# Selective state space scan (2048 channels, 16 states) with layernorms and a ternary FFN: one scan instruction per pair of states, and three orders moved

## The chip, the cores and the metric

One Trainium2 chip, 8 cores, one sequence of the batch of 8 on each core; the cores do not talk to each other. The metric is the device time in microseconds of the slowest core. The median of 3 runs of the kernel before is 1402.45 us (1402.38 to 1412.46).

## What is computed

Cut to what matters here; x has shape (8, 2048, 2048), that is batch, time l, channel d.

```python
x_dbl = einsum('bld,kd->blk', x, x_proj_w)            # 128 + 16 + 16 columns
delta = softplus(einsum('blr,dr->bld', x_dbl[..., :128], dt_proj_w) + dt_proj_b)
Bm, Cm = x_dbl[..., 128:144], x_dbl[..., 144:160]     # 16 states n
dae = exp(delta[..., None] * -exp(A_log))             # b, l, d, n
dbx = delta[..., None] * Bm[:, :, None, :] * x[..., None]
def step(state, inp):                                 # over l
    dae, dbx, c = inp
    state = dae * state + dbx
    return state, einsum('bdn,bn->bd', state, c)
y = scan(step, zeros) + x * D_param
x = layernorm(x + y)
out = einsum('bln,nk->blk', x, weight) * scale        # the FFN, then two rescalings by its norm
...
x = layernorm(x + out)
```

## The kernel before, in words

**Layout and stages.** Channels lie on partitions, 128 at a time (16 channel tiles), time on the free axis, cut in 4 chunks c of 512. A step k is one pair p of states (8 pairs, NP) of one channel tile j of one chunk; STEPS = 128 steps make a chunk, NK = 512 steps all of them, and st is the step within its chunk. Every engine runs its own program, a loop over k written out by hand, and semaphores tie the programs together. There is no planner: what an engine does at a step, and in which order, is the order of the code.

**One step.** TensorE makes u*B for both states (`tensor_b`, L638): four matmuls with the transposed u (`uT`) as weights and a diagonal of B (`diagB`) as moving operand, 256 columns each, time and state interleaved, into one half of the PSUM tile `pa` (`ps_b`, two halves, so step k waits for the scan of step k-2). ScalarE makes the decays (`scalar_dae`, L802): two exponentials of 512 into one of three slots of `dae_x`. VectorE runs two scans of 512 (`vector_scan`, L1021), one for each state, from the state kept of the chunk before (`state`, from chunk 1 on; in chunk 0 from 0.0), into `h`, which has one slot for each p, so that step k waits for whoever reads the slot of step k-8. For six of eight p (GP) GpSimd multiplies `h` by C (`gpsimd_cmul`, L400, `g<-h,C_rep`), and TensorE sums `g` over the states (`tensor_y`, L604); for the other two (TP) the SyncE queue transposes `h` into `hT` (`sync_ht`, L278) and TensorE does it (`tensor_yt`, L621). Once for each channel tile, TensorE makes delta before the softplus (L587), ScalarE its exponential and logarithm (L793, L799), GpSimd u (`u_b`, L389), SyncE its transpose (`sync_ut`, L314), and ScalarE keeps the last column of `h` (`scalar_state`, L815, in two halves, all but the last chunk) and evacuates the result (`scalar_r`, L824).

**Beside it, the tokens of the chunk before** (steps st of chunk c work for c-1; those of the last chunk come after the last scan, in a fifth pass of the loop called the tail here). The FFN runs from st 16 on TensorE, 5 matmuls a step, 17 for each of its 16 column tiles kt (`tensor_ffn`, L689). Its weights come from DRAM into two slots `w_sl` (`sync_w`, L332: the load of kt waits until the matmuls of kt-2 are done). ScalarE evacuates each (`e_k`, L861) and SyncE transposes that into `eT` (L261). In `sync_tokens` (L251) the transpose of kt, which waits for ScalarE, stands ahead of the load of kt+2:

```python
if st == kt_done(kt):
    e.wait_ge(S["e_ev"], n + 1)
    e.dma_start_transpose(out=s.eT[...], in_=s.e_k[:, n % 2, :])
if st == (kt_done(kt - 2) if kt >= 2 else kt):
    s.sync_w(e, (c + 1) * NKT + kt)
```

Squares of rows follow on ScalarE (L874 at st 52 to 60, L883 at st 74 to 80), and from st 90 the second residual, in four blocks of 8 steps: ScalarE scales (L912), GpSimd adds (L514, `r_b<-eT,rT` by the profile's names), ScalarE squares, normalises (L945, L923 to L929, L935), SyncE stores.

**For the chunk after.** TensorE makes its B, C (st 90 to 93) and the low rank part of delta (st 106 to 109); ScalarE evacuates them at st 95 (L784) and 111 (L768), and SyncE spreads C over the partitions (`C_rep`, `sync_crep`, L303, at st 122 to 129), each load waiting for the last product that reads the old C. GpSimd builds the diagonals: `diagB` (L416) in the last 8 steps of a chunk, `diagC` (L428) at st 126 and 1; for chunk 0 VectorE builds them before the first scan.

## Time and profile before

| what | value |
|---|---|
| median of 3 runs | 1402.45 us |
| profiled execution, its own time | 1404.34 us |
| span of its slowest core (7) | 1402.7 us |
| spans of the other cores | 1394.2 to 1402.5 us |
| busy: VectorE, GpSimd, ScalarE, TensorE | 1234.8, 1027.4, 989.0, 965.8 us |
| first scan starts, last scan ends | 44.3 us, 1271.3 us |

The span is the time from the first to the last instruction of a core; 1.64 us of the execution's own time lie around it. Times are in microseconds from the start of the span. The rows further down are all of core 7 of that execution. In a row of instructions the two numbers ahead are start and duration, xN is how many were merged into one piece, and what stands in brackets is the idle time of that engine just before and who ended it.

### The profile page before, as it was taken

To read this page: it belongs to the slowest core of one execution; us is meant where nothing else is said; L and a number is where in the kernel's file an instruction comes from. 1 tells how busy PE (TensorE), PEld (TensorE's weight loads), DVE (VectorE), ACT (ScalarE), POOL (GpSimd) and SP (SyncE) were. 2 spreads that over 40 slices of the span, in tenths; PEclk is the share of its full clock that TensorE was granted. 3 is DMA by queue.
4 is the path that set the end of the run, shared out by engine and by line. 5 is a ranking of instruction groups with operands and counts; after the bars stand their busy time and mean duration, and the time that the engine had idled before them with its cause. 6 is when DMAs were issued, how large, how long until landed. Compare 5 with 4: busy or idle time off the path is not lost.

```text
span 1402.7 us, 21367 instructions; the slowest of 8 cores (1394.2 to 1402.7 us)
## 1 busy us (share of the span) xinstructions
PE 965.8 (69%) x5520; PEld 506.8 (36%) x5520; DVE 1234.8 (88%) x1121; ACT 989.0 (71%) x1625; POOL 1027.4 (73%) x624
## 2 busy tenths in 40 slices
PE   3465666666698876766788876666799876657660
PEld 0233344333344442333344443333344443333220
DVE  2999999999999999999898999999899999992014
ACT  2566666766676978997576978997677988981134
POOL 2588777879976777999986778999977778992000
PEclk9589778998999998787799997887799997789995
DMA  7477756653387742233588632333467531334733
GB/s 104 92 130 118 112 95 115 93 112 61 87 152 148 134 85 46 68 90 98 81 149 143 137 70 52 69 94 85 97 132 146 125 65 35 91 95 103 168 98 120
DMA packets 267750, 143.49 MB, mean 102 GB/s; under 512 B 243376, under 2 KB 251760, under 8 KB 265328
## 3 DMA queue, kind: packets, MB, share of 16 engines
q1 hardware_dynamic: 258384, 124.17, 41.7%
q0 software_dynamic: 9248, 17.96, 8.6%
q8 instruction: 49, 0.80, 0.3%
q14 instruction: 69, 0.57, 0.2%
HBM read 84.34 MB, written 25.23 MB: 78 GB/s over the span
## 4 chain that ended last, share of the span: by engine, by line
DVE 34%; issue 23%; ACT 15%; DMA 9%; POOL 7%; PE 7%; SPq 3%; DVEq 1%; ACTq 0%; POOLq 0%
DVE h L1036 32%; ACT dae_x L811 10%; DMA w_sl<-wbf 5%; POOL g L410 4%; PE pb L722 3%; PE pa L650 2%; POOL r_b L514 2%; DMA x_b<-xT 1%; SPq L261 1%; DMA hT<-h 1%; POOL diagB L421 1%; ACT e_k L861 1%; DVE diagB L421 1%; SPq L328 1%; ACT r_b L935 1%
## 5 line engine op out<-in xcount | busy, mean ns | idle before, releaser
L410 POOL TENSOR_TENSOR g<-h,C_rep 128x1024 bf16<-128x1024 bf16 x384 | 812.1, 2125 | 208.5 <-DVE h L1036 198.2
L1036 DVE TENSOR_TENSOR_SCAN h<-dae_x,state,pa 128x512 bf16<-128x512 f32 x768 | 903.3, 1262 | 25.2 <-PE pa L650 15.6
L811 ACT ACTIVATE dae_x<-delta,c_A 128x512 f32<-128x512 bf16 x1024 | 679.8, 715 | 278.6 <-DVE h L1036 277.4
L650 PE MATMUL pa<-diagB,uT 128*128 128x256 bf16 x2048 | 363.8, 308 | 291.9 <-DVE h L1036 282.5
L650 PEld LDWEIGHTS pa<-diagB,uT 128*128 128x128 bf16 x2048 | 190.7, 106 | 521.8 <-issue 477.2
L722 PE MATMUL pb<-r_b,w_sl 128*128 128x512 bf16 x1024 | 260.5, 385 | 48.9 <-DMA w_sl<-wbf 48.5
L1036 DVE TENSOR_TENSOR_SCAN h<-dae_x,pa 128x512 bf16<-128x512 f32 x256 | 286.6, 1197 | 4.8 <-PE pa L650 4.3
L613 PE MATMUL pb<-g,eye_b 128*128 128x512 bf16 x384 | 171.1, 446 | 7.8 <-ACT r_b L831 4.2
L615 PE MATMUL pb<-g,eye_b 128*128 128x512 bf16 x384 | 168.7, 439 | 0.0
L722 PEld LDWEIGHTS pb<-r_b,w_sl 128*128 128x128 bf16 x1024 | 97.8, 99 | 168.9 <-issue 71.2
L632 PE MATMUL pb<-diagC,hT 128*128 128x128 bf16 x1024 | 92.8, 243 | 8.7 <-DMA hT<-h 8.7
L397 POOL TENSOR_TENSOR u_b<-delta,x_b 128x512 bf16<-128x512 bf16 x64 | 75.9, 1186 | 25.1 <-ACT delta L799 25.1
L632 PEld LDWEIGHTS pb<-diagC,hT 128*128 128x128 bf16 x1024 | 81.0, 111 | 34.8 <-issue 23.3
L861 ACT ACTIVATE e_k<-pb,c_scl 128x512 bf16<-128x512 f32 x64 | 43.2, 675 | 60.0 <-PE pb L722 60.0
L455 DVE TENSOR_SCALAR tok<-tok 128x4 f32<-128x4 f32 x1 | 0.2, 171 | 59.8 <-ACT r_b L874 59.8
L613 PEld LDWEIGHTS pb<-g,eye_b 128*128 128x128 bf16 x384 | 42.2, 110 | 23.1 <-issue 13.5
L514 POOL TENSOR_TENSOR r_b<-eT,rT 128x2048 f32<-128x2048 bf16 x12 | 48.8, 4066 | 1.0 <-ACT eT L912 0.9
L615 PEld LDWEIGHTS pb<-g,eye_b 128*128 128x128 bf16 x384 | 42.7, 111 | 9.3
L421 POOL TENSOR_TENSOR diagB<-eye_b,bcT 128x1024 bf16<-128x1024 bf16 x24 | 45.5, 1908 | 0.0
L831 ACT ACTIVATE r_b<-pb 128x512 bf16<-128x512 f32 x64 | 36.9, 577 | 10.7 <-PE pb L618 10.7
L793 ACT ACTIVATE delta<-pb,c_dtb 128x512 bf16<-128x512 f32 x64 | 42.8, 669 | 0.6 <-PE pb L587 0.6
L587 PE MATMUL pb<-du_b,c_dtw 128*128 128x512 bf16 x64 | 28.4, 446 | 17.0 <-ACT du_b L768 8.1
(120 smaller groups left out, 531.6 us busy)
## 6 DMA issues: line engine op xcount, KB each, us to landing
w_sl<-wbf SPq DMA_DIRECT2D x80, 512.0 KB, 4.3
out<-r_b SPq DMA_DIRECT2D x13, 1024.0 KB, 4.2
x_b<-xT POOLq DMA_DIRECT2D x16, 512.0 KB, 8.0
wbf<-wsw POOLq DMA_DIRECT2D x16, 512.0 KB, 6.4
C_rep<-bcscr SPq DMA_DIRECT2D x24, 256.0 KB, 3.8
hT<-h SPq DMA_TRANSPOSE x128, 3.3
out<-diagB SPq DMA_DIRECT2D x2, 1024.0 KB, 5.5
uT<-u_b SPq DMA_TRANSPOSE x64, 2.5
```

The costliest lines, as they stand in the source:

```text
L397: e.tensor_tensor(s.u_b[:, j % 2, :], s.delta[:, j % 3, :], s.x_slot(j), ALU.mult).then_inc(S["u"], 1)
L410: e.tensor_tensor(s.g[:, g % NG, :, :], s.h[:, p, :, :], s.C_rep[:, GP.index(p), :, :], ALU.mult).then_inc(S["cmul"], 1)
L421: e.tensor_tensor(s.diagB[:, p, :, :, :], s.eye_b[:].unsqueeze(1).unsqueeze(3).broadcast_to([128, NTB, 128, 2]), s.bcT[:, :, 2 * p:2 * p + ...
L514: e.tensor_tensor(s.r2_b[:], s.eT[:, tb, :], s.rT[:, tb, :], ALU.add).then_inc(S["r2"], 1)
L613: e.matmul(s.ps_y, s.eye_b[:], s.g[:, g % NG, 0, :], start=(p == 0), stop=False)
L615: e.matmul(s.ps_y, s.eye_b[:], s.g[:, g % NG, 1, :], start=False, stop=False).then_inc(S["y_mm"], 1)
L632: mm = e.matmul(s.ps_y[:, tb * 128:(tb + 1) * 128], s.hT[:, w, n * NTB + tb, :], s.diagC[:, w, tb, n, :], start=False, stop=False, skip_gr ...
L650: mm = e.matmul(out[:, tb * 256:(tb + 1) * 256], s.uT[:, j % 3, tb, :], s.diagB[:, p, tb, :, :].rearrange("p t n -> p (t n)"), start=True, ...
L722: mm = e.matmul(s.ps_f(g), s.w_sl[:, g % 2, i - 1, :], s.r_b[:, ((c - 1) * NDT + i - 1) % NR, :], start=False, stop=(i == NDT))
L811: ac = e.activation(s.dae_x[:, k % 3, i, :], s.delta[:, j % 3, :], AF.Exp, scale=s.c_A[:, n:n + 1])
L861: act(s.e_k[:, n % 2, :], s.ps_f(n), AF.Copy, scale=s.c_scl[:, kt:kt + 1]).then_inc(S["e_ev"], 1)
L1036: sc = e.tensor_tensor_scan(s.h[:, p, i, :], s.dae_x[:, k % 3, i, :], s.ps_b[:, k % 2, :, i], init, ALU.mult, ALU.add)
```

## The change

**Scan.** `vector_scan` issues one scan of 1024 elements for a pair where it issued two of 512. The decays of the two states lie side by side, and so do the two parts of u*B, for which `diagB`, and the half of `ps_b`, change from time by state to state by time. The scan starts from the kept value of the first state. For the second one the decay at its first time step is 0 (column 0 of the second part of each slot of `dae_x`, written once by VectorE; ScalarE writes columns 1 to 511 only), and what the kept value would have given, exp(delta*A) at the first time step times the kept value, is added to u*B by TensorE.

**TensorE.** `tensor_b` issues eight matmuls of 128 columns where it issued four of 256, and from chunk 1 on, after the first pair of them, one of a single column that adds `carry` through the unit matrix.

**Carry.** Once for each channel tile of chunks 1 to 3, two tiles ahead: ScalarE copies the first column of delta and makes 8 exponentials of it (`scalar_first`, at p = 3, the second instruction waiting for the first and for GpSimd's previous carry), and GpSimd multiplies them by the kept states (`gpsimd_carry`, at p = 6, behind the product of p = 5).

**Orders.** The load of `w_sl` for kt+2 stands ahead of the wait for `e_k` of kt on the SyncE queue. The loads of `C_rep` come four steps later (st 126 to 133). ScalarE evacuates B, C and the low rank part of delta one step earlier (st 94 and 110).

```diff
@@ diagB and its PSUM tile: state by time
-            s.diagB = sb("diagB", [128, NP, NTB, 128, 2], BF16)
+            s.diagB = sb("diagB", [128, NP, NTB, 2, 128], BF16)
...
-            s.ps_b = pa[:].rearrange("p (k t n) -> p k t n", k=2, n=2)
+            s.ps_b = pa[:].rearrange("p (k n t) -> p k n t", k=2, n=2)
@@ sync_program
-            if c + 1 < NCH and st - (STEPS - 6) in GP:
-                s.sync_crep(e, c + 1, st - (STEPS - 6))
-            if 1 <= c < NCH and st + 6 in GP:
-                s.sync_crep(e, c, st + 6)
+            if c + 1 < NCH and st - (STEPS - 2) in GP:
+                s.sync_crep(e, c + 1, st - (STEPS - 2))
+            if 1 <= c < NCH and st + 2 in GP:
+                s.sync_crep(e, c, st + 2)
@@ sync_tokens
+        for kt in range(NKT):
+            if st == (kt_done(kt - 2) if kt >= 2 else kt):
+                s.sync_w(e, (c + 1) * NKT + kt)
         for kt in range(NKT):
             if st == kt_done(kt):
...
-            if st == (kt_done(kt - 2) if kt >= 2 else kt):
-                s.sync_w(e, (c + 1) * NKT + kt)
@@ gpsimd_program
+            if p == 6 and NDT <= j + 2 < NJ:
+                s.gpsimd_carry(e, j + 2)
...
+    def gpsimd_carry(s, e, j):
+        S = s.sem
+        e.wait_ge(S["a0"], j - NDT + 1)
+        e.wait_ge(S["st_ev"], (j - NDT) * 2 + 2)
+        if j - NDT >= 3:
+            e.wait_ge(S["b_mm"], (j - 2) * NP)
+        e.tensor_tensor(
+            s.carry[:, j % 3, :], s.a0_f[:],
+            s.state[:, j % NDT, :].rearrange("p (q n) -> p q n", n=2)[
+                :, :, 1], ALU.mult).then_inc(S["carry"], 1)
@@ tensor_b
         for tb in range(NTB):
-            mm = e.matmul(
-                out[:, tb * 256:(tb + 1) * 256], s.uT[:, j % 3, tb, :],
-                s.diagB[:, p, tb, :, :].rearrange("p t n -> p (t n)"),
-                start=True, stop=True, skip_group_check=True)
+            for n in range(2):
+                mm = e.matmul(
+                    s.ps_b[:, k % 2, n, tb * 128:(tb + 1) * 128],
+                    s.uT[:, j % 3, tb, :], s.diagB[:, p, tb, n, :],
+                    start=True, stop=True, skip_group_check=True)
+            if tb == 0 and c > 0:
+                if p == 0:
+                    e.wait_ge(S["carry"], j - NDT + 1)
+                e.matmul(s.ps_b[:, k % 2, 1, 0:1], s.eye_b[:],
+                         s.carry[:, j % 3, p:p + 1], start=False, stop=True,
+                         skip_group_check=True)
@@ scalar_program
+            if p == 3 and NDT <= j + 2 < NJ:
+                s.scalar_first(e, j + 2)
...
-            if st == S_BC + 5 and c + 1 < NCH:
+            if st == S_BC + 4 and c + 1 < NCH:
                 s.scalar_bc(e, c + 1)
-            if st == S_DU + 5 and c + 1 < NCH:
+            if st == S_DU + 4 and c + 1 < NCH:
@@ scalar_dae, scalar_first
-        for i in range(2):
-            n = j % NDT * NST + 2 * p + i
-            ac = e.activation(s.dae_x[:, k % 3, i, :], s.delta[:, j % 3, :],
-                              AF.Exp, scale=s.c_A[:, n:n + 1])
+        n = j % NDT * NST + 2 * p
+        e.activation(s.dae_x[:, k % 3, 0, :], s.delta[:, j % 3, :], AF.Exp,
+                     scale=s.c_A[:, n:n + 1])
+        e.activation(s.dae_x[:, k % 3, 1, 1:TL], s.delta[:, j % 3, 1:TL],
+                     AF.Exp, scale=s.c_A[:, n + 1:n + 2]
+                     ).then_inc(S["dae"], 1)
+
+    def scalar_first(s, e, j):
...
+        e.wait_ge(S["sp_ln"], j + 1)
+        if n > 0:
+            e.wait_ge(S["a0"], n)
+        e.activation(s.d0_f[:], s.delta[:, j % 3, 0:1], AF.Copy
+                     ).then_inc(S["d0"], 1)
+        e.wait_ge(S["d0"], n + 1)
+        if n > 0:
+            e.wait_ge(S["carry"], n)
+        e.activation(s.a0_f[:], a_odd, AF.Exp, scale=s.d0_f[:, 0:1]
+                     ).then_inc(S["a0"], 1)
@@ vector_scan
-        for i in range(2):
-            n = 2 * p + i
-            init = s.state[:, j % NDT, n:n + 1] if c > 0 else 0.0
-            sc = e.tensor_tensor_scan(
-                s.h[:, p, i, :], s.dae_x[:, k % 3, i, :],
-                s.ps_b[:, k % 2, :, i], init, ALU.mult, ALU.add)
-        sc.then_inc(S["scan"], 1)
+        n = 2 * p
+        init = s.state[:, j % NDT, n:n + 1] if c > 0 else 0.0
+        e.tensor_tensor_scan(
+            s.h[:, p, :, :].rearrange("p n t -> p (n t)"),
+            s.dae_x[:, k % 3, :, :].rearrange("p n t -> p (n t)"),
+            s.ps_b[:, k % 2, :, :].rearrange("p n t -> p (n t)"),
+            init, ALU.mult, ALU.add).then_inc(S["scan"], 1)
```

## Rows read from the trace of the kernel before

**Rows 1.** The page's groups by form: count, busy us, mean ns, idle before, releasers.

```profile
L1036 DVE TENSOR_TENSOR_SCAN h<-dae_x,state,pa 128x512 bf16<-128x512 f32 x768 | 903.3, 1262 | 25.2 <-PE pa L650 15.6 <-DMA hT<-h 6.7 <-POOL g L410 2.0
L811 ACT ACTIVATE dae_x<-delta,c_A 128x512 f32<-128x512 bf16 x1024 | 679.8, 715 | 278.6 <-DVE h L1036 277.4
L1036 DVE TENSOR_TENSOR_SCAN h<-dae_x,pa 128x512 bf16<-128x512 f32 x256 | 286.6, 1197 | 4.8 <-PE pa L650 4.3
```

**Rows 2.** Timeline of VectorE, a run of chunk 0 and one of chunk 3.

```profile
313.60 15.67 DVE L1036 TENSOR_TENSOR_SCAN h<-dae_x,pa 128x512 bf16<-128x512 f32 x14
...
1013.15 258.19 DVE L1036 TENSOR_TENSOR_SCAN h<-dae_x,state,pa 128x512 bf16<-128x512 f32 x220 [0.23 <-PE pa L650]
```

**Rows 3.** Groups by form: weight loads, small instructions, the diagonals on VectorE.

```profile
L650 PEld LDWEIGHTS pa<-diagB,uT 128*128 128x128 bf16 x2048 | 190.7, 106 | 521.8 <-issue 477.2
L421 DVE TENSOR_TENSOR diagB<-eye_b,bcT 128x1024 bf16<-128x1024 bf16 x8 | 11.1, 1454 | 12.6 <-DMA bcT<-bc 12.6
L433 DVE TENSOR_TENSOR diagC<-eye_b,bcT 128x1024 bf16<-128x1024 bf16 x2 | 2.4, 1214 | 0.0
L502 POOL TENSOR_TENSOR tok<-tok 128x1 f32<-128x1 f32 x12 | 2.3, 190 | 1.7
L954 DVE MEMSET sel_b<- 128x1 bf16 x1 | 0.1, 59 | 0.0
```

**Rows 4.** Timeline of VectorE in the tail: two tiny instructions in a row.

```profile
1370.70 0.16 DVE L477 TENSOR_SCALAR tok<-tok 128x4 f32<-128x4 f32 x1
1370.78 0.16 DVE L478 TENSOR_SCALAR tok<-tok 128x4 f32<-128x4 f32 x1
```

**Rows 5.** Timeline of TensorE in the FFN stretch of chunk 1.

```profile
446.44 0.60 PE L650 MATMUL pa<-diagB,uT 128*128 128x256 bf16 x4
446.87 0.61 PE L632 MATMUL pb<-diagC,hT 128*128 128x128 bf16 x8
447.31 0.38 PE L722 MATMUL pb<-r_b,w_sl 128*128 128x512 bf16 x1
```

**Rows 6.** Chain that ended last, in order of time: start, us, what; in the tail.

```profile
1282.18 0.08 PE pb L672 x4
1282.26 1.55 PE pb L722 x7
...
1284.77 1.18 SPq L261
...
1286.04 4.19 DMA w_sl<-wbf
...
1357.24 3.63 PE pb L722 x16
```

**Rows 7.** Timeline of ScalarE in the second residual of chunk 1.

```profile
599.69 2.00 ACT L912 ACTIVATE eT<-eT,tok 128x2048 bf16<-128x2048 bf16 x1
...
609.29 0.28 ACT L923 ACTIVATE tok<-tok 128x1 f32<-128x1 f32 x1
...
610.16 1.32 ACT L811 ACTIVATE dae_x<-delta,c_A 128x512 f32<-128x512 bf16 x2
...
619.22 2.00 ACT L912 ACTIVATE eT<-eT,tok 128x2048 bf16<-128x2048 bf16 x1
```

**Rows 8.** Timeline of GpSimd at the boundary of chunks 1 and 2.

```profile
621.51 4.07 POOL L514 TENSOR_TENSOR r_b<-eT,rT 128x2048 f32<-128x2048 bf16 x1 [0.53 <-ACT eT L912]
...
664.41 4.21 POOL L410 TENSOR_TENSOR g<-h,C_rep 128x1024 bf16<-128x1024 bf16 x2
```

**Rows 9.** Timeline of VectorE at that boundary.

```profile
666.78 4.90 DVE L1036 TENSOR_TENSOR_SCAN h<-dae_x,state,pa 128x512 bf16<-128x512 f32 x4 [1.27 <-POOL g L410]
675.06 14.16 DVE L1036 TENSOR_TENSOR_SCAN h<-dae_x,state,pa 128x512 bf16<-128x512 f32 x12 [3.38 <-DMA hT<-h]
```

**Rows 10.** Waits of the SyncE queue: us in total, times, longest.

```profile
SPq L308 <- POOL g L410: 60.1, 15, 5.4
```

**Rows 11.** Waits of TensorE in the FFN stretch of chunk 2: total, times, longest.

```profile
PE pb L722 <- DMA w_sl<-wbf: 8.3, 5, 3.6
```

More of the change, by code:

```diff
@@ L38 @@
     "mrow_mm", "ffn_mm",
-    "a_exp", "d1_add", "bc_ev", "du_ev", "sp_exp", "sp_ln", "dae", "st_ev",
+    "a_exp", "d1_add", "d0", "a0", "carry", "zero_col", "bc_ev", "du_ev", "sp_exp", "sp_ln", "dae", "st_ev",
     "r_ev", "mhi_ev", "mean_ev", "mrow_ev", "chi_ev", "cw_ev", "e_ev", "srr", "see", "see_v",
@@ L157, in build @@
             s.tok = sb("tok", [128, 37, NTB], F32)
+            s.d0_f = sb("d0_f", [128, 1], F32)
+            s.a0_f = sb("a0_f", [128, NP], F32)
+            s.carry = sb("carry", [128, 3, NP], BF16)
             s.x_b = sb("x_b", [128, 24, TL], BF16)
@@ L178, in build @@
             s.r2_b = sb("r2_b", [128, DM], F32)
-            late_a = s.diagB[:].rearrange("p k b t n -> p (k b t n)"
+            late_a = s.diagB[:].rearrange("p k b n t -> p (k b n t)"
                                           ).bitcast(F32)
@@ L422, in diag_b @@
             s.diagB[:, p, :, :, :],
-            s.eye_b[:].unsqueeze(1).unsqueeze(3).broadcast_to(
-                [128, NTB, 128, 2]),
-            s.bcT[:, :, 2 * p:2 * p + 2].unsqueeze(2).broadcast_to(
-                [128, NTB, 128, 2]), ALU.mult).then_inc(S["diag"], 1)
+            s.eye_b[:].unsqueeze(1).unsqueeze(2).broadcast_to(
+                [128, NTB, 2, 128]),
+            s.bcT[:, :, 2 * p:2 * p + 2].unsqueeze(3).broadcast_to(
+                [128, NTB, 2, 128]), ALU.mult).then_inc(S["diag"], 1)
     def diag_c(s, e, c, w):
@@ L647, in tensor_b @@
             e.wait_ge(S["scan"], k - 1)
-        out = s.ps_b[:, k % 2, :, :].rearrange("p t n -> p (t n)")
         for tb in range(NTB):
-            mm = e.matmul(
-                out[:, tb * 256:(tb + 1) * 256], s.uT[:, j % 3, tb, :],
-                s.diagB[:, p, tb, :, :].rearrange("p t n -> p (t n)"),
-                start=True, stop=True, skip_group_check=True)
-            if tb == NTB - 1:
-                mm.then_inc(S["b_mm"], 1)
+            for n in range(2):
[9 more added lines that the diff above has]
+                         skip_group_check=True)
+        mm.then_inc(S["b_mm"], 1)
     def tensor_misc(s, e, k, c, st):
@@ L952, in vector_program @@
         S = s.sem
+        e.memset(s.dae_x[:, :, 1, 0:1], 0.0).then_inc(S["zero_col"], 1)
         e.memset(s.avg_b[:], RD).then_inc(S["memsets"], 1)
@@ L1032, in vector_scan @@
         e.wait_ge(S["b_mm"], k + 1)
[L1033 to L1039 removed]
+        if k == 0:
+            e.wait_ge(S["zero_col"], 1)
+        n = 2 * p
[5 more added lines that the diff above has]
+            init, ALU.mult, ALU.add).then_inc(S["scan"], 1)
 _NC = None
```

5 lines of the change are left out of this document (4 added, 1 removed).

## The prediction

> **What bounds the kernel now.** I read the groups by form first: VectorE's scans are busy for 903.3 and 286.6 us, and the idle time ahead of them is 25.2 and 4.8 us in all [rows 1]. So from 44 to 1271 us VectorE sets the pace, and what has to be known is what a scan costs in a row of scans, not alone. That is in its timeline [rows 2]: 220 scans without a break take 258.19 us, so one follows the other after (258.19 - 1.26)/219 = 1.173 us in chunks 1 to 3; in chunk 0 it is (15.67 - 1.20)/13 = 1.113 us. A step is two of these, 2.346 us, and a channel tile of 8 steps takes 18.8 us. Next I read who waits for VectorE: ScalarE 277.4 us ahead of the decays [rows 1], so on the whole there is room beside the scans, but it is a mean. Stretch by stretch three places have none: ScalarE in the second residual [rows 7], GpSimd at the chunk boundary [rows 8], and the load of the FFN weights [rows 6, 11]. The last is the whole story of the tail after 1271 us, where VectorE has nothing to do.
>
> **The scan.** The work per element stays; one instruction of two goes. The fixed part of a scan has two pieces. A scan that starts from a kept state takes 1.173 us, one that starts from 0.0 takes 1.113 us at the same 512 elements [rows 2]: 0.06 us for fetching the start value, which is now fetched once. The rest of the fixed part no row shows by itself. It lies between nothing and 0.08 us, the distance of two tiny instructions in a row [rows 4]; a memset of one element takes 0.059 us [rows 3], and I take 0.05, a little under that. Gain per step: 0.05 us in chunk 0, 0.11 us after it; 128 x 0.05 + 384 x 0.11 = 6.4 + 42.2 = **48.6 us** where VectorE stays the bound (bounds 23.0 with nothing, 64.0 with 0.08). A step then takes 2.346 - 0.11 = 2.236 us and a tile 17.9 us. The Trainium skill (DVE: opcode table, instruction layouts, handler registers and perf-mode slots, section 6, Datapath and trigger behaviour) says that the scan runs at half throughput; with the 0.96 GHz of its page VectorE: DVE Perf Modes (Specifications) 512 elements would need an estimated 1.067 us, and 0.046 of the 1.113 us would be fixed. The sum would be 46.8 instead of 48.6; no row here tells the two apart.
>
> **TensorE.** Four matmuls of 256 columns take 446.87 - 446.44 = 0.43 us, eight of 128 with eight loads of weights take 447.31 - 446.87 = 0.44 us [rows 5]: the split costs 0.01 us a step. The single column is bounded by 0.02 (four of them in 0.08 us, [rows 6]) and 0.055 us (an eighth of 0.44); I take 0.05, since it loads its own weights. In the FFN stretch, the fullest one, a tile costs 8 x 0.43 + 2 x 0.44 for B and the transposed pairs, and 54 matmuls of 512 columns (12 for y, 2 single ones, 40 of the FFN) at twice 0.1075 = 0.215 us: 3.4 + 0.9 + 11.6 = 15.9 us. With 8 x 0.06 more it is 16.4 of the new 17.9 us, so the cover is there, but thin. The Trainium skill (TensorE: Matmul & The Clock Gate, Back-to-back issue gap) gives about 81 ns for a sustained matmul of 128 columns. The rows have 55, and by the page's figure TensorE would become the bound; that is a rival below.
>
> **ScalarE.** The decays keep their count and length to within one element in 512. New are two small dependent instructions for each of 46 tiles. Three such take 610.16 - 609.29 = 0.87 us [rows 7], so 0.29 each and 0.6 us a tile. Mostly they go into the 277.4 us of waiting. Not in the second residual: from one L912 to the next, 8 steps, ScalarE needs 619.22 - 599.69 = 19.5 us [rows 7] where VectorE needs 18.8; three slots of decays absorb the first excess. Other tiles there need about half a microsecond less, so I take 19.2 + 0.6 = 19.8 against 17.9. The first of four tiles uses up the lead, the fourth falls into the next part, two cost 2 us each: 4 us x 3 chunks = **12 us lost** (6 to 20). What VectorE gains there is given back. The wait for the previous carry holds ScalarE only if GpSimd is more than five steps behind, which happens at the boundary, where VectorE waits for GpSimd anyhow.
>
> **GpSimd at the boundary.** From 621.51 us, when ScalarE's last L912 lets it go, it works without a gap through products, diagonals and a carry up to the product that ends in the middle of the piece at 664.41 [rows 8]; the scan at 666.78 waits for that one [rows 9]. This is 45 us of GpSimd's own work, for 20 steps. A faster scan only waits longer there: 20 x 0.11 = 2.2 us of the gain are not had, and two carries, at 0.19 us [rows 3] and a wait around each, add 0.5. Twice (chunks 1 to 2 and 2 to 3; at the first boundary no residual goes ahead): **5.4 us lost** (2 to 8).
>
> **The queues.** After that wait VectorE stalls 3.38 us for `hT` [rows 9], since SyncE was held in the loads of `C_rep` by GpSimd's products, 60.1 us in all [rows 10], with the transposes of `h` and u queued behind it. Four steps later these products are nearly all done. All such waits are 6.7 us [rows 1], and I count **6.7 won**: GpSimd, which would be late next, has by then worked off its excess (below 6.7 if it has not; down to 3). Cost of the later load: a product could wait for its C; it has four steps, 9 us, for it. In the FFN stretches VectorE loses time because TensorE waits for `w_sl`, 8.3 us in chunk 2 alone, the longest 3.6 [rows 11]. The new order takes from the load the evacuation and the issue of the transpose: in the tail 1282.26 + 1.55 = 1283.8, when the matmuls end, to 1286.04, 2.2 us [rows 6]. That covers most of such waits; of the 15.6 us that VectorE waited for TensorE from chunk 1 on, which take in the stalls behind the late evacuations of B, C and delta [rows 1], I take **10 won** (4 to 13). The transposes moved behind the load have two column tiles of time before ScalarE needs the slot. GpSimd's queue of loads is not touched.
>
> **Before the first scan.** VectorE builds `diagB` in the layout that `diagC` has: 8 x (1.454 - 1.214) = **1.9 us won** [rows 3].
>
> **The tail.** Now the load for the third column tile starts 2.2 us after the matmuls of the first, takes 4.19 us, to 1290.2, and the last of fourteen ends at 1357.24 + 3.63 = 1360.9 us [rows 6]: 70.7 us, 10.1 for a pair, since the load for kt+2 waits for kt and two slots alternate. Without the 2.2 us a pair takes 4.2 + 3.6 and a few tenths of waking up, 8.2 us. SyncE also has to issue, for each column tile, one load and up to three transposes at 1.2 us, so about 4.2 us; I take 4.15 for one: 58 us, and the first starts 2.2 us earlier. 70.7 - 58 + 2.2 = 14.9; **14 won** (5 if denser loads slow each other down, 21 if only TensorE's 3.6 to 3.7 us counts).
>
> **Sum.** 48.6 - 12 - 5.4 + 6.7 + 10 + 1.9 + 14 = 63.8 us. Span 1402.7 - 63.8 = 1338.9; with the 1.6 us around it 1340.5, against its own 1404.3. The median lies 1.9 us below that execution, so the forecast is **1339 us**.
>
> **Rivals.**
> *The fixed part is small*: only the start value is saved, 23.0 us of 48.6. Then ScalarE's excess is smaller too (19.8 against 18.3, 8 us lost instead of 12) and the boundary costs 1.5 us less: 1339 + 25.6 - 5.5 = 1359. For it: no row shows the cost by itself. Against it: even a memset of one element takes 0.059 us. 0.13.
> *The page's 81 ns*: the group of B takes 8 x 0.081 + 0.05 = 0.70 us, a tile of the FFN stretch 15.9 + 8 x 0.27 = 18.1 instead of 17.9 us, so TensorE sets the pace and nothing is left to catch up with after a late load: 0.2 x 7 tiles x 3 = 4, and the 10 us of the queues are not had: 1353. Against it the 0.44 us [rows 5]. 0.06.
> *ScalarE and GpSimd are no bound*, their work slides into the gaps of neighbouring tiles: 17 us more, 1322. Against it the tile of 19.5 us. 0.04.
> *The tail stays bound by its loads* at 5 us won: 1348. 0.09.
> *Slower than before*: the loads of weights of neighbouring small matmuls don't hide. At 0.106 us each [rows 3] a group of nine takes 0.95 + 0.44 = 1.4 us, a tile of the FFN stretch 15.9 + 7.7 = 23.6 us where it was 18.8: 4.8 x 7 x 3 = 101 us more, less the some 45 us won elsewhere: 1458. It decides from 0.43 + 2.9/8 = 0.79 us a group. [Rows 5] speak against it: the loads of L632 hide. 0.02.
>
> **How the numbers follow.** The forecast has 0.66, with a range of its own of 1326 to 1352. The range of 1324 to 1362 takes in the small fixed part, the 81 ns and the slow tail, and leaves out the slower case, the case without a bound and the ends of several terms at once. Two kernels within 1% cannot be told apart here by a measurement of this length. Faster by over 1% (below 1388): 0.97; within 1%: 0.01; slower: 0.02.
>
> **What would show it.** A row of scans of chunk 3: distance 2.24 us (2.29 if the fixed part is small); the eight matmuls of B within 0.45 us; the waits of VectorE for `hT` gone, those for GpSimd at the boundary longer; VectorE idle in each of three second residuals by some 4 us, ended by ScalarE; the tail's column tiles 4.1 us apart. The prediction would be wrong by the scan if one of 1024 elements costs as much as two of 512, and by the stretches if a wait stands in the FFN stretch for something else than the weights.

## The result, and the profile after

The median of 4 runs is **1349.49 us** (1346.07 to 1350.49) where the kernel before took 1403.69 beside it: a ratio of 0.9597 (0.9554 to 0.964) from the single runs, faster; the two medians alone give 0.961. The forecast was 1339, its range 1324 to 1362. The profiled execution took 1349.57 us, its slowest core (2) has a span of 1348.0 us, the others 1333.7 to 1341.9. Which core is slowest changes from run to run. In some executions the cores of one die run at a lower granted clock and take some per cent longer; medians and ratios below leave these out, and the profile of c12, taken in such an execution, is read on cores 0 to 3 alone.

The groups by form of the kernel after (count, busy us, mean ns, idle before, releasers), against [rows 1]:

```profile
L1081 DVE TENSOR_TENSOR_SCAN h<-dae_x,state,pa 128x1024 bf16<-128x1024 f32 x384 | 863.6, 2323 | 27.8 <-ACT dae_x L837 13.8 <-PE pa L668 10.9 <-POOL g L428 2.5
L1081 DVE TENSOR_TENSOR_SCAN h<-dae_x,pa 128x1024 bf16<-128x1024 f32 x128 | 281.1, 2264 | 5.8 <-PE pa L668 5.1
```

VectorE's idle time did not shrink with the scans, 33.6 us where it was 30.0; it changed its names. `hT` (6.7 us) is gone, and ScalarE, which was in neither row, has 13.8 us, of which 3.2 are in truth GpSimd's (see the boundary below).

The timeline of VectorE after: a run of chunk 0, the start of the FFN stretches of chunks 1 and 2, the second residual and the boundary of chunks 1 and 2, and a run of chunk 3, against [rows 2, 9]:

```profile
83.39 15.35 DVE L1081 TENSOR_TENSOR_SCAN h<-dae_x,pa 128x1024 bf16<-128x1024 f32 x7
...
421.94 141.18 DVE L1081 TENSOR_TENSOR_SCAN h<-dae_x,state,pa 128x1024 bf16<-128x1024 f32 x63 [4.37 <-PE pa L668]
563.56 18.15 DVE L1081 TENSOR_TENSOR_SCAN h<-dae_x,state,pa 128x1024 bf16<-128x1024 f32 x8 [0.45 <-ACT dae_x L837]
582.56 15.92 DVE L1081 TENSOR_TENSOR_SCAN h<-dae_x,state,pa 128x1024 bf16<-128x1024 f32 x7 [0.84 <-ACT dae_x L837]
...
602.33 18.16 DVE L1081 TENSOR_TENSOR_SCAN h<-dae_x,state,pa 128x1024 bf16<-128x1024 f32 x8 [1.34 <-ACT dae_x L837]
621.61 26.96 DVE L1081 TENSOR_TENSOR_SCAN h<-dae_x,state,pa 128x1024 bf16<-128x1024 f32 x12 [1.12 <-ACT dae_x L837]
649.67 2.35 DVE L1081 TENSOR_TENSOR_SCAN h<-dae_x,state,pa 128x1024 bf16<-128x1024 f32 x1 [1.10 <-POOL g L428]
653.61 18.11 DVE L1081 TENSOR_TENSOR_SCAN h<-dae_x,state,pa 128x1024 bf16<-128x1024 f32 x8 [1.59 <-ACT dae_x L837]
...
705.30 157.21 DVE L1081 TENSOR_TENSOR_SCAN h<-dae_x,state,pa 128x1024 bf16<-128x1024 f32 x70 [3.06 <-PE pa L668]
...
979.06 197.24 DVE L1081 TENSOR_TENSOR_SCAN h<-dae_x,state,pa 128x1024 bf16<-128x1024 f32 x88 [0.49 <-PE pa L668]
```

A step of chunk 3 takes (197.24 - 2.32)/87 = 2.240 us, one of chunk 0 (15.35 - 2.26)/6 = 2.181. Between its waits each stretch runs without a break; the waits stand at the start of the FFN stretch, in the second residual and at the boundary.

ScalarE after, in the second residual of chunk 1 and at the boundary, against [rows 7], and the two products of GpSimd at that boundary:

```profile
566.94 1.99 ACT L955 ACTIVATE eT<-eT,tok 128x2048 bf16<-128x2048 bf16 x1
...
585.94 1.99 ACT L955 ACTIVATE eT<-eT,tok 128x2048 bf16<-128x2048 bf16 x1
...
592.67 1.91 ACT L988 ACTIVATE eT<-r_b 128x2048 bf16<-128x2048 f32 x1 [0.33 <-POOL r_b L532]
...
605.71 1.99 ACT L955 ACTIVATE eT<-eT,tok 128x2048 bf16<-128x2048 bf16 x1
...
652.11 0.72 ACT L835 ACTIVATE dae_x<-delta,c_A 128x512 f32<-128x512 bf16 x1 [2.12 <-DVE h L1081]
```

```profile
647.28 2.15 POOL L428 TENSOR_TENSOR g<-h,C_rep 128x1024 bf16<-128x1024 bf16 x1
...
651.22 2.15 POOL L428 TENSOR_TENSOR g<-h,C_rep 128x1024 bf16<-128x1024 bf16 x1
```

The scaling (L955, the old L912) comes every 19.0 and 19.77 us, and VectorE is held to it though its tile needs 17.9. One wait in that stretch is not ScalarE's own work: at 592.67 it waits for GpSimd's sum.

At the boundary the profile puts the wait of the scan at 653.61 down to ScalarE. Its decays had long been made: those of 652.11 begin when the scan of 649.67 ends (652.02), and with three slots of `dae_x` they are for the third scan after that one. What the scan waited for is GpSimd's product of eight steps earlier, which reads its slot of `h`: it ends at 651.22 + 2.15 = 653.37, 0.24 us ahead of the scan, as the product of 647.28 ends 0.24 us ahead of the scan at 649.67. So both waits of the boundary, 2.69 us, are GpSimd's.

TensorE after, the group of B and the next instruction in the FFN stretch of chunk 3, against [rows 5], and its waits for weights (total, times, longest), against 48.5 us in 31 before:

```profile
1046.45 0.27 PE L668 MATMUL pa<-diagB,uT 128*128 128x128 bf16 x2 [0.30 <-DVE h L1081]
1046.57 0.17 PE L675 MATMUL pa<-carry,eye_b 128*128 128x1 bf16 x1
1046.59 0.49 PE L668 MATMUL pa<-diagB,uT 128*128 128x128 bf16 x6
1046.92 0.38 PE L631 MATMUL pb<-g,eye_b 128*128 128x512 bf16 x1
```

```profile
PE pb L745 <- DMA w_sl<-wbf: 20.3, 15, 4.4
```

Eight matmuls and the single column take 1046.92 - 1046.45 = 0.47 us for 0.43 before, so the loads of weights hide; the rival with unhidden loads (from 0.79 us a group) is out, and so is the one with 81 ns a matmul (0.70).

The chain that ended last, in the tail, against [rows 6]:

```profile
1242.85 3.47 PE pb L745 x16
...
1246.46 0.70 ACT e_k L904
...
1247.22 1.20 SPq L267
...
1249.81 1.24 SPq L332
...
1251.14 4.13 DMA w_sl<-wbf
...
1255.40 3.63 PE pb L745 x16
1259.10 6.25 DMA w_sl<-wbf
...
1265.48 5.29 PE pb L745 x16
...
1303.95 3.47 PE pb L745 x16
```

The tail after the last scan takes 1348.0 - 1228.9 = 119.1 us where it was 131.4. Its weight loads still stand on the chain. At 1259.10 a load follows the matmuls at once, without the evacuation between. The load of 1251.14 does not: the SyncE queue, behind an evacuation, is issuing transposes (of `e_k`, L267, and of the last chunk's rows, L332) until then.

### The profile page after: what moved, and what is told of

The parts are those of the page before. It is cut to its first block, busy times and chain, and to the rows that moved or that the text cites. A ratio compares the mean times of both kernels' runs of the same rounds, so it can differ in the third digit from the quotient of the medians.

```text
span 1348.0 us, 26244 instructions; the slowest of 8 cores (1333.7 to 1348.0 us)
## 1 busy us (share of the span) xinstructions
PE 964.9 (72%) x7952; PEld 573.4 (43%) x7952; DVE 1189.6 (88%) x610; ACT 1000.8 (74%) x1721; POOL 1034.5 (77%) x672
## 3 DMA queue, kind: packets, MB, share of 16 engines
q8 instruction: 68, 1.11, 0.4%
## 4 chain that ended last, share of the span: by engine, by line
DVE 26%; issue 22%; ACT 19%; POOL 12%; PE 11%; DMA 6%; SPq 3%; ACTq 0%; DVEq 0%; POOLq 0%
DVE h L1081 24%; ACT dae_x L837 9%; POOL g L428 7%; ACT dae_x L835 5%; PE pb L745 5%; DMA w_sl<-wbf 4%; PE pa L668 2%; POOL diagB L439 2%; POOL r_b L532 2%; POOL u_b L403 1%; SPq L332 1%; DMA x_b<-xT 1%; PE pb L631 1%; PE pb L650 1%; PE pb L633 1%
## 5 line engine op out<-in xcount | busy, mean ns | idle before, releaser
L1081 DVE TENSOR_TENSOR_SCAN h<-dae_x,state,pa 128x1024 bf16<-128x1024 f32 x384 | 863.6, 2323 | 27.8 <-ACT dae_x L837 13.8
L668 PE MATMUL pa<-diagB,uT 128*128 128x128 bf16 x4096 | 371.4, 238 | 261.4 <-DVE h L1081 248.9
L835 ACT ACTIVATE dae_x<-delta,c_A 128x512 f32<-128x512 bf16 x512 | 367.3, 717 | 214.3 <-DVE h L1081 213.4
L668 PEld LDWEIGHTS pa<-diagB,uT 128*128 128x128 bf16 x4096 | 286.5, 106 | 452.2 <-issue 434.4
L837 ACT ACTIVATE dae_x<-delta,c_A 128x511 f32<-128x511 bf16 x512 | 361.9, 707 | 0.0
L1081 DVE TENSOR_TENSOR_SCAN h<-dae_x,pa 128x1024 bf16<-128x1024 f32 x128 | 281.1, 2264 | 5.8 <-PE pa L668 5.1
L745 PE MATMUL pb<-r_b,w_sl 128*128 128x512 bf16 x1024 | 260.1, 385 | 20.4 <-DMA w_sl<-wbf 20.3
L631 PE MATMUL pb<-g,eye_b 128*128 128x512 bf16 x384 | 168.3, 438 | 32.9 <-POOL g L428 17.0
L633 PE MATMUL pb<-g,eye_b 128*128 128x512 bf16 x384 | 167.4, 436 | 0.0
L675 PE MATMUL pa<-carry,eye_b 128*128 128x1 bf16 x384 | 67.0, 175 | 0.0
L631 PEld LDWEIGHTS pb<-g,eye_b 128*128 128x128 bf16 x384 | 41.8, 109 | 39.6 <-issue 39.3
```

The lines of the kernel that those rows point to most:

```text
L631: e.matmul(s.ps_y, s.eye_b[:], s.g[:, g % NG, 0, :], start=(p == 0), stop=False)
L633: e.matmul(s.ps_y, s.eye_b[:], s.g[:, g % NG, 1, :], start=False, stop=False).then_inc(S["y_mm"], 1)
L668: mm = e.matmul(s.ps_b[:, k % 2, n, tb * 128:(tb + 1) * 128], s.uT[:, j % 3, tb, :], s.diagB[:, p, tb, n, :], start=True, stop=True, skip_ ...
L745: mm = e.matmul(s.ps_f(g), s.w_sl[:, g % 2, i - 1, :], s.r_b[:, ((c - 1) * NDT + i - 1) % NR, :], start=False, stop=(i == NDT))
L835: e.activation(s.dae_x[:, k % 3, 0, :], s.delta[:, j % 3, :], AF.Exp, scale=s.c_A[:, n:n + 1])
L837: e.activation(s.dae_x[:, k % 3, 1, 1:TL], s.delta[:, j % 3, 1:TL], AF.Exp, scale=s.c_A[:, n + 1:n + 2]).then_inc(S["dae"], 1)
```

## The experiments

In all twelve kernels, the two controls among them, the five kinds of DMA transposes are plain copies of as many bytes in pieces of 256 bytes, so their data stand untransposed and the outputs are others; the instructions of the engines and the waits are the kernel's own. The SyncE queue is lighter in them (an issue of 0.59 us for 1.2), and so each is read against its control. Medians in us, ratios to the original kernel before on the same chip:

| run | edit | median | ratio (95%) |
|---|---|---|---|
| c1_before_copy | control, before | 1394.51 | 0.9929 (0.9899, 0.9959) |
| c2_after_copy | control, after | 1339.36 | 0.9526 (0.9490, 0.9561) |
| c3_two_scans | two scans of 512 again | 1369.62 | 0.9743 (0.9712, 0.9773) |
| c4_orders_only | only the orders | 1366.31 | 0.9723 (0.9691, 0.9754) |
| c5_old_w_order | old order of weights | 1367.73 | 0.9719 (0.9694, 0.9744) |
| c6_no_first | carry factors once only | 1339.88 | 0.9522 (0.9500, 0.9545) |
| c7_tail5 | five slots in the tail | 1337.29 | 0.9500 (0.9479, 0.9522) |
| c8_half_y | half of the sum over states | 1338.29 | 0.9508 (0.9486, 0.9529) |
| c9_two_zero | two scans, second from 0.0 | 1355.07 | 0.9670 (0.9653, 0.9686) |
| c10_old_crep | old place of the C loads | 1343.37 | 0.9588 (0.9572, 0.9604) |
| c11_gap9 | residual blocks 9 steps apart | 1337.18 | 0.9538 (0.9524, 0.9553) |
| c12_tail5_x_late | five slots, x loads late | 1330.80 | 0.9462 (0.9422, 0.9502) |

c1 to c4, c5 to c8 and c9 to c11 shared a chip each, c12 had its own; across chips the ratios are compared. The waits in this table are VectorE's in chunks 1 to 3, from its timeline, as means over the eight cores: for TensorE (PE) in the FFN stretch, for ScalarE in the second residual and to the end of the chunk (PE where it says so), and at the start of the next for `hT` and GpSimd (POOL; what the profile puts down to ScalarE there, 3.2 us in most of these kernels, ends with a product of GpSimd as above).

| run | FFN | residual | start | tail |
|---|---|---|---|---|
| before | 9.8 | PE 2.4 | hT 6.5, POOL 2.0 | 131.2 |
| after | 6.0 | 10.5 | POOL 5.7 | 116.4 |
| c1 | 1.7 | PE 2.2 | hT 6.9, POOL 2.2 | 125.7 |
| c2 | 4.0 | 10.1 | POOL 5.6 | 112.7 |
| c3 | 1.2 | 2.3 | POOL 2.9 | 113.1 |
| c4 | 0.7 | 1.9 | POOL 2.7 | 111.5 |
| c5 | 10.0 | 10.4 | POOL 5.6 | 126.1 |
| c6 | 1.8 | 10.1 | POOL 5.9 | 113.6 |
| c7 | 3.3 | 10.3 | POOL 5.6 | 108.9 |
| c8 | 1.8 | 10.2 | POOL 5.7 | 111.8 |
| c9 | 1.1 | 7.3 | POOL 4.5 | 111.4 |
| c10 | 1.7 | 10.3 | hT 7.6, POOL 5.6 | 112.6 |
| c11 | 2.2 | 5.5, PE 4.4 | POOL 7.0 | 111.9 |

**The controls.** 

> The kernel before with all 324 transposes of the SyncE queue turned into plain copies of the same size in pieces of 256 bytes; the data is thus not transposed, which changes the values computed and nothing in the instructions of the five engines. A control. If the transposes matter only by their bytes: 1403 us as before (1395 to 1406), scans 1.173 us apart, ScalarE and GpSimd the same; if by their own length, the waits for hT and for weights and the tail get shorter: 1385 us.

> The changed kernel with the same copies in place of transposes. A control for all that follow: 1349 us as with transposes (1341 to 1352), 52 to 56 us below the other control; if the length of a transpose matters, the gain of the two moved loads shrinks and the distance of the two controls is 40 us.

They are 55.2 us apart, the two kernels 54.2, so the change as a whole is the same in them. Not every term is: in the FFN stretches VectorE waits 9.8 us before and 6.0 after, but 1.7 and 4.0 in the controls. The copies take away most of the waits there that the kernel before had, and what the controls show of the FFN stretch holds for the lighter queue.

**The scan alone** (layout, carry and orders stay).

```diff
-        e.tensor_tensor_scan(
-            s.h[:, p, :, :].rearrange("p n t -> p (n t)"), ...
+        for i in range(2):
+            n = 2 * p + i
+            init = s.state[:, j % NDT, n:n + 1] if c > 0 else 0.0
+            sc = e.tensor_tensor_scan(
+                s.h[:, p, i, :], s.dae_x[:, k % 3, i, :],
+                s.ps_b[:, k % 2, i, :], init, ALU.mult, ALU.add)
```

> The changed control with the pair's scan cut in two again (each of 512, each from its kept value; the second value is multiplied by the zero decay). Layout, carry and orders stay. Theory 1 (an instruction and a start value saved are the gain of VectorE): scans 1.173 us apart in chunks 1 to 3 and 1.113 in chunk 0, 46.5 us more of scanning, of which some 11 come back because ScalarE and GpSimd no longer make VectorE wait: 34 us above the changed control (29 to 39). Theory 2 (the orders make most of the gain): 3 to 15 us above.

It took 30.3 us more than its control, as theory 1 had it. VectorE's timeline there has one piece of 95 scans:

```profile
998.99 111.37 DVE L1090 TENSOR_TENSOR_SCAN h<-dae_x,state,pa 128x512 bf16<-128x512 f32 x95
```

That is (111.37 - 1.26)/94 = 1.171 us a scan, 2.343 a step, as before. Of the 46.5 us that scans of 1024 save, a third is lost to the waits that come with them: ScalarE goes from 2.3 to 10.1 us, GpSimd from 2.9 to 5.6, the FFN stretch from 1.2 to 4.0. The second experiment on the scan has the same two scans with `if c > 0 and i == 0`:

> The changed control with the pair again as two scans of 512, the second one from 0.0 instead of the kept value; its decay at the first time step stays 0, so the start value had no effect on the output. Theory 1 (the fixed part of a scan has two pieces, 0.06 us for the start value and 0.045 us for the instruction): a step of chunks 1 to 3 costs 2.286 us, between the 2.240 of one scan and the 2.346 of two; 23 us of scan time come back from the 1369.6 of the control with two scans, of which a third goes into waits for ScalarE and GpSimd, so 1352 to 1356. Theory 2 (the start value costs nothing, the 0.06 us of chunk 0 against the others have another cause): 1369. Theory 3 (all of the gain is the start value): 1341.

It took 1355.07 us, between the two, as theory 1 had it (by the ratio 1357 us on the control's chip, 1 us above its range). Its timeline has the two pitches side by side, 1.11 us after a scan from 0.0 and 1.17 after one from a kept value:

```profile
562.09 1.20 DVE L1090 TENSOR_TENSOR_SCAN h<-dae_x,pa 128x512 bf16<-128x512 f32 x1
563.20 1.26 DVE L1090 TENSOR_TENSOR_SCAN h<-dae_x,state,pa 128x512 bf16<-128x512 f32 x1
564.37 1.20 DVE L1090 TENSOR_TENSOR_SCAN h<-dae_x,pa 128x512 bf16<-128x512 f32 x1
```

So the start value is one piece of the fixed part, 0.06 us, and belongs to the scan that has it, not to the chunk; the instruction itself is the other.

**The orders alone** (the kernel before with the three moved orders, nothing else).

> The control of before with the three moved orders alone (load of the FFN weights ahead of the copy of the evacuated tile, C loads four steps later, two evacuations one step earlier). Theory 1: tail 13 us shorter, the 4 to 7 us of waits for hT gone, 3 to 7 us of waits for weights gone: 23 us below the control of before (18 to 28). Theory 2: over 35 us below. Rival 3 (the orders only pay with the faster scan): less than 10 us below.

It won 28.2 us on its control: 14.2 in the tail, 6.9 for `hT`, the rest smaller waits and the slowest core (by the means it is 23.3). c3 and c4 add up to 58.5 where both together give 55.2. The 3.3 us between are the distance of c3 from c4, two kernels with the same orders and two scans of 512, so they are the price of the layout and the carry and no quarrel between orders and scan; on one chip, with ratios of 0.9743 and 0.9723, they are within what a measurement can tell.

**The order of the weights.**

```diff
-        for kt in range(NKT):
-            if st == (kt_done(kt - 2) if kt >= 2 else kt):
-                s.sync_w(e, (c + 1) * NKT + kt)
         for kt in range(NKT):
             if st == kt_done(kt):
...
+            if st == (kt_done(kt - 2) if kt >= 2 else kt):
+                s.sync_w(e, (c + 1) * NKT + kt)
```

> The changed control (copies for transposes) with the load of the FFN weights put back behind the wait for the evacuation and its copy. Theory 1: the tail is 12 to 14 us longer (126 us instead of 112.7, as in the control of before), and in the FFN stretches VectorE waits 3 to 8 us more for TensorE, since TensorE has next to nothing left to catch up with: 18 us above the changed control (15 to 22). Rival: in the FFN stretch the order does nothing, only the tail changes: 13 us above.

By the ratios it costs 27 us (some 6 either way, across two chips), more than either theory had: 13.4 in the tail, 6.0 in the FFN stretches, the rest in chunk 0 and in which core is slowest (the mean over cores is 22.4 us longer). The chain in its tail has the old sequence, matmuls, evacuation, issue of the copy, load:

```profile
1254.51 3.63 PE pb L752 x16
...
1258.28 0.70 ACT e_k L911
...
1259.04 0.59 SPq L264
...
1259.72 5.32 DMA w_sl<-wbf
```

This is the largest piece of the change after the scan. In these copies it grew with the scan: with the old order VectorE waits 1.7 us in the FFN stretches at 2.35 us a step (c1) and 10.0 at 2.24; with the new one 0.7 (c4) and, in the five kernels whose FFN stretch is the control's (c2, c6, c7, c10, c11), 1.7 to 4.0. With the transposes in place the old order cost 9.8 at 2.35 already, and no run has it at 2.24.

**ScalarE's small instructions** (`scalar_first` runs for the first tile only; later carries use that tile's factors).

```diff
-            if p == 3 and NDT <= j + 2 < NJ:
+            if p == 3 and j + 2 == NDT:
                 s.scalar_first(e, j + 2)
```

> The changed control without the two small instructions of ScalarE for each tile: the decays of the first time step are computed for one tile only and used for all others (part of the computation left out). Theory 1 (ScalarE is the bound in the second residual, partly by these 0.6 us a tile): VectorE's waits for ScalarE from st 73 to the end of a chunk, 10.1 us a core in the control, fall to 4 to 6 us, the rest being due to the shorter scans: 5 us below the changed control (3 to 8). Rival (these waits come from the shorter scans alone, or from GpSimd's add): they stay above 8.5 us and the time within 1.5 us.

By the ratio the time is the control's, and the waits for ScalarE are 10.1 us as there. The timelines of core 4: ScalarE in the control and in this kernel, at the square of the second block, and GpSimd in this kernel:

```profile
588.24 1.91 ACT L996 ACTIVATE eT<-r_b 128x2048 bf16<-128x2048 f32 x1 [0.33 <-POOL r_b L540]
```

```profile
587.30 1.91 ACT L996 ACTIVATE eT<-r_b 128x2048 bf16<-128x2048 f32 x1 [0.88 <-POOL r_b L540]
```

```profile
563.86 4.06 POOL L540 TENSOR_TENSOR r_b<-eT,rT 128x2048 f32<-128x2048 bf16 x1 [0.30 <-ACT eT L963]
583.14 4.07 POOL L540 TENSOR_TENSOR r_b<-eT,rT 128x2048 f32<-128x2048 bf16 x1 [0.25 <-issue]
602.62 4.06 POOL L540 TENSOR_TENSOR r_b<-eT,rT 128x2048 f32<-128x2048 bf16 x1 [0.46 <-ACT eT L963]
```

The 0.55 us saved turn up whole in the wait for GpSimd, whose sums come 19.28 and 19.48 us apart with almost no idle time. Two engines, not one, need 19 to 20 us for a block of 8 steps here.

**More room for a block** (`R2_GAP` 9 for 8).

> The changed control with the four blocks of the second residual nine steps apart instead of eight, so that ScalarE and GpSimd have 20.2 us for a block where they need some 19.2 to 19.8. Theory 1 (GpSimd works without a break from the first block to after the boundary, so that what VectorE does not wait for in the second residual it waits for at the boundary): the 10 us of waits for ScalarE go, but at two of three chunks most of it comes back as waits for GpSimd's products: 1334 to 1338. Rival (as the prediction has it, ScalarE's own work alone is late): the whole 10 us are won, 1329. Second rival (the last block then ends three steps, 6.7 us, later and pushes GpSimd's work at the boundary by as much): 1342 to 1346.

By the ratio nothing is won (0.9538 for 0.9526). VectorE's waits in chunks 1 to 3 are 19.1 us in all for 20.1: in the residual and after it 9.9 us are left, of which the profile puts 5.5 down to ScalarE and 4.4 to TensorE, and GpSimd's at the start go from 5.6 to 7.0. At the boundary of core 2, where the control has 1.11 us for GpSimd:

```profile
646.37 2.35 DVE L1089 TENSOR_TENSOR_SCAN h<-dae_x,state,pa 128x1024 bf16<-128x1024 f32 x1 [1.90 <-POOL g L436]
```

The time is in the range of theory 1, but not by its mechanism: the waits of the residual did not go. The expectation set 20.2 us for a block against a need of 19.2 to 19.8, and left out that a ninth step brings two decays (0.61 us each in a row of them) and, at three of four steps, a product of 2.1 us. By an estimate from these rows nine steps need 20.4 us and more of ScalarE and 19.3 + 1.6 = 20.9 of GpSimd, so that 20.2 us is still too little, and the experiment doesn't tell which of the two engines is the one to relieve.

**The C loads** (in their old place, four steps earlier).

> The changed control with the loads of C_rep four steps earlier, as before. Theory 1 (SyncE is held in these loads by GpSimd's products and hT stands behind them): VectorE waits for hT again, some 6.5 us over two boundaries, of which a part is what it would have waited for ScalarE and GpSimd there (5.6 us): 1342 to 1346. Rival (with the faster scan GpSimd is later, and the loads hold SyncE longer): 8 us and more, 1348 or above. Second rival (the order was no cause, the waits went for another reason): 1339.

`hT` is back on the list of VectorE's waits (total, times, longest; core 7), and SyncE waits 67.5 us in these loads where it was 60.1 before [rows 10]:

```profile
DVE h L1089 <- DMA hT<-h: 7.7, 3, 2.8
```

The median is 4.0 us above the control's; by the ratio, 0.9588 of the 1403.55 of the control's chip, it would be 1345.7. Both lie in the 1342 to 1346 of theory 1, and that the order was the cause of the waits for `hT` is shown.

**TensorE's room in the FFN stretch** (one of the two matmuls that sum `g` is left out).

> The changed control without the second of the two matmuls that sum the products of a pair over the states (half of that sum is left out): 1.3 us less for TensorE in each tile. Theory 1 (with the shorter scans TensorE is all but the bound in the FFN stretch, so what it loses at the slow clock at the start of it or to a late load goes to VectorE): VectorE's waits for TensorE there, 4.0 us a core in chunks 1 to 3 against 1.2 with two scans, fall to 1 to 2 us: 3 us below the changed control (1 to 5). Rival (they are late loads or the clock, whatever TensorE has left): 4 us stay, time within 1 us; or, if less work lets TensorE's clock fall, slower.

VectorE's waits there fall from 4.0 to 1.8 us, and the time by 2.5 us by the ratios, within what a measurement can tell. Neither decides: c6 and c10, which leave the FFN stretch as it is, have 1.8 and 1.7 us too. The stretch from 990 to 1150 us, the control and this kernel, core 3 of both: length, busy time (instructions) of PE, PEld, DVE, ACT and POOL, granted clock, DMA share, GB/s.

```profile
990.00:1150.00 160.00, 133.27 (x1138) 77.29 (x1136) 160.00 (x73) 138.03 (x233) 130.25 (x91) 0.95 0.43 100
```

```profile
990.00:1150.00 160.00, 130.38 (x1069) 76.59 (x1066) 160.00 (x72) 138.98 (x233) 131.19 (x93) 0.85 0.40 102
```

69 recorded matmuls fewer, and TensorE is busy only 2.9 us less: the granted clock fell from 0.95 to 0.85, a mean of stretches at 2.4 and at 1.2 GHz. Over the whole program it is 0.79 on every core of this kernel, 0.87 to 0.88 in the control.

**The tail's loads** (five slots in the tail, three of them in the decays' buffers, a load waiting for the tile five back).

```diff
-            if st == (kt_done(kt - 2) if kt >= 2 else kt):
+            ahead = 5 if c == LAST else 2
+            if st == (kt_done(kt - ahead) if kt >= ahead else kt):
```

> The changed control with five slots for the FFN weights in the tail (three of them in the decays' buffer, free after the last scan), loads five column tiles ahead. Theory 1 (the tail is bound by the round of matmuls, load, matmuls over two slots): column tiles 3.7 us apart instead of 4.1, TensorE back to back; tail 7 us shorter, 105 us: 7 us below the changed control (4 to 9). Rival (the transfers or SyncE's issues are the bound): less than 2 us below.

3.8 us are won in the tail, and no load is on its chain any more; a column tile takes 3.67 us, TensorE's own:

```profile
1246.34 3.45 PE pb L778 x16
...
1250.01 3.45 PE pb L778 x16
```

So the two slots cost about 4 us in the control, whose column tiles are 3.9 us apart (its mean over cores, not the 4.1 of the expectation), not the 7 expected. This holds for copies, whose issue takes SyncE 0.59 us; with transposes of 1.2 us five slots were not run.

**The best version** (c7 and the x loads of the next chunk, `S_XQ`, at st 72, 74, 76, 78 instead of 20, 30, 44, 74).

> The changed control with two more edits: five slots instead of two for the FFN weights of the tail (the three more are the buffers of the decays, free by then), and the four loads of x for the next chunk at st 72 to 78 instead of 20 to 74, behind the FFN stretch. Theory 1 (the tail was bound by its loads and is now by TensorE's 3.67 us a column tile; the x loads share the DMA engines with the FFN weights, and VectorE's 4 us of waits in the FFN stretch are half their doing): 4 us from the tail and 2 us from the stretch, 1333 to 1335 where the control takes 1339.4, a ratio of 0.949 to 0.950 to the kernel before. Rival (the waits of the FFN stretch come from TensorE, which has no room there, whenever the x loads run): 4 us from the tail alone, as with the five slots by themselves, 1335 to 1337, a ratio of 0.950 to 0.951, and the late x loads could even delay B and C of the next chunk.

It took 1328.39 to 1331.62 us. Its ratio is 0.9462, 9 us under the control's: more than theory 1 had, though its interval (0.9422 to 0.9502) reaches into both theories, and the 5 us below c7 are not clear of noise. The waits are: on cores 0 to 3, from the first scan to the end of the last FFN stretch, VectorE waits 0.5 to 2.2 us for TensorE, in c7 5.5 to 10.7. So the rival, by which the waits stay whenever the x loads run, is out. VectorE's waits for TensorE from 60 to 560 us, core 2 of the control and of this kernel:

```profile
DVE h L1089 <- PE pa L676: 7.3, 5, 4.6
```

```profile
DVE h L1114 <- PE pa L701: 1.7, 3, 1.0
```

The gain beyond the tail lies in chunk 0, with its 4.6 us stall (TensorE waits 4.4 us for a load of weights there, 1.5 in c12), and at the start of chunk 1's FFN stretch. There the loads of x, 512 KB each, ran beside those of the weights.

## Why the prediction was right, and by what it was off

The main mechanisms were right and so was the sign of each term; the layout of the diagonals was not, and the waits for TensorE were mis-sized. The time is 10.5 us above the forecast: 9.1 are in the spans, and the rest is mostly that the profiled execution before was 1.9 us above its median and the one after is at it. The slowest cores make the gain look small: the mean span of the eight cores fell by 58.9 us (1399.6 to 1340.7), theirs by 54.7, and core 2 after is 6 us behind the next. Core 7 before against core 2 after, in us won, from the rows above:

| term | predicted | measured | from |
|---|---|---|---|
| scans | 48.6 | 46.5 | 128 x (2.226 - 2.181) + 384 x (2.346 - 2.240) |
| ScalarE, second residual | -12 | -10.6 | 13.8 less the 3.2 at two boundaries |
| GpSimd at the boundary | -5.4 | -3.7 | 2.0 - 2.5 - 3.2 |
| `hT` | 6.7 | 6.7 | gone |
| waits for TensorE | 10 | 3.9 | 15.6 - 10.9, and 4.3 - 5.1 in chunk 0 |
| before the first scan | 1.9 | 0.8 | 44.3 - 43.5 |
| tail | 14 | 12.3 | 131.4 - 119.1 |
| sum | 63.8 | 55.9 | spans: 1402.7 - 1348.0 = 54.7 |

**The scan.** The fixed part of the instruction is 0.045 us where 0.05 was taken, that of the start value 0.06 (shown by c9). The estimate by the Trainium skill (DVE: opcode table, instruction layouts, handler registers and perf-mode slots, section 6, Datapath and trigger behaviour; clock from VectorE: DVE Perf Modes, Specifications) put 0.046 of a scan from 0.0 into the fixed part, and 46.8 us into the sum; the trace now gives a slope of (2.181 - 1.113)/512 = 2.086 ns an element and 46.5 us. The trace agrees: two cycles of that clock are 2.083 ns by an estimate from the page's figure.

**The waits for TensorE** are the mis-sized term: the step booked "10 won (4 to 13)" of the 15.6 us from chunk 1 on, and there 4.7 were won (6.2 as a mean over the cores: 3.8 in the FFN stretches, 2.4 in the second residual); with chunk 0, which it left out, 3.9. The order of the queue does what the step said, since with the old one the faster kernel waits 10.0 us in the FFN stretches instead of 4.0 (c5). What the step left out is that the faster scan takes TensorE's slack away at the same time: in the copies, c3 and c4 have 1.2 and 0.7 us of waits at 2.35 us a step, c2 and its like 1.7 to 4.0 with the same order at 2.24. How much of the shortfall this makes with the transposes in place no run separates. By the prediction's own figures TensorE needs 16.4 of 17.9 us there, 0.19 us of room a step, so that a stall of 2 us needs ten steps to be made good; the step said "the cover is there, but thin" and priced the thinness at nothing. It also took all the waits for those of the queue. Before, they were spread over the whole stretch; after, they stand at its start, at 378 to 422 and at 705 us, and c12 shows that where the x loads run elsewhere nearly all of them in chunks 0 and 1 go. The loads of x were in no term of the sum.

**ScalarE** in the second residual was right in size and only half right in cause. The two small instructions, in 48 tiles and not 46, were to cost 0.6 us a block. c6 takes them away and wins nothing, because GpSimd's block of 19.3 us comes to the same; the excess is the block itself, 19.0 to 19.8 us against 17.9. c3 and c9 show that it is the pace that brings it out: 2.3 us of waits at 2.34 us a step, 7.3 at 2.28, 10.1 at 2.24.

**GpSimd at the boundary** was right in mechanism: its own work sets the time, and the faster scan waits longer for it. The waits are at two scans in a row (1.10 us at 649.67, 1.59 at 653.61, and 1.38 and 1.59 at the next boundary), both for products, though the profile names ScalarE for the second. Together they came to less than predicted, within the range of 2 to 8.

**Before the first scan** 1.9 us were booked for `diagB` in the layout of `diagC`. The diagonals on VectorE take 1453 ns on average after as they did before [rows 3]: the layout was never the cause (see below). The mean of eight hid that it was of two kinds. The 0.8 us in the table are no gain to be explained: over the eight cores the first scan starts at 44.5 us before and 44.1 after.

**The tail** was to be 58 us for fourteen column tiles; from 1246.32 to 1307.42 they took 61.1, 4.36 each. Two loads of 6.25 and 4.74 us and one tile at a lower clock are the difference; that is core 2 alone, and on the other seven cores the fourteen took 57.8 to 59.5 us. The step was right that loads and SyncE's issues stay the bound: the load of 1251.14 waits for the issues, those of 1259.10 and 1287.48 are long themselves, and with five slots and the short issues of copies a tile takes 3.67 us.

## What to carry to other kernels

When the engine that sets the pace gets faster, ask of each stretch how much room the second engine has per step, and how long it then takes to make good a stall of a given length: a load that was hidden before can come out because the time for catching up went, and the gain booked for a better queue must be taken at the new pace. Price a moved load at the queue it leaves, but look as well for what else uses the DMA engines at that time; moving the x loads won some 5 us by the ratios beside the tail's 4. When a profile names an engine for a wait, see whether what the instruction needed of it had long been done; at the boundary it had. Before a difference of two means is booked to a layout, look at the shortest and longest of the instructions.
